# An edge pass with compare and scaling operands in PSUM, and boundary-row work of a chunk spread over later steps

**Profile.** One profiled execution on the slowest core, in us unless ns is written; L12 is line 12 of the kernel. 1 busy time (PEld: TensorE's weight loads), 2 busy tenths in 40 slices (PEclk: granted clock), 3 DMA queues, 4 the chain that ended last, 5 costly groups with the idle time before them and its releaser, 6 DMA issues. The chain is left out here.

```text
span 2132.7 us, 26122 instructions
## 1 busy us (share of the span) xinstructions
PE 1796.8 (84%) x7604; PEld 1244.6 (58%) x7605; DVE 1121.6 (53%) x3166; ACT 1020.1 (48%) x2372; POOL 585.1 (27%) x549
## 2 busy tenths in 40 slices
PE   1159999999577888888877854899989999999998
PEld 1054344444454656565655633677778777877777
DVE  4858788887465867676766652645452000311011
ACT  0035455555254556555564543445446454554442
POOL 2500000000777777777777700000000000000000
PEclk7569999999677778888787987999999999999999
DMA  4215555555545556465655523433324333363432
GB/s 125 80 14 169 172 192 188 194 195 200 174 130 140 153 146 174 140 174 139 175 162 141 145 70 126 133 104 119 104 64 139 111 111 118 92 210 124 136 124 59
DMA packets 285459, 291.32 MB, mean 137 GB/s; under 512 B 88753, under 2 KB 248182, under 8 KB 285046
## 3 DMA queue, kind: packets, MB, share of 16 engines
q1 hardware_dynamic: 235094, 186.23, 28.4%
q0 software_dynamic: 24192, 67.12, 12.1%
q10 hardware_dynamic: 26016, 36.15, 4.7%
HBM read 201.92 MB, written 87.48 MB: 136 GB/s over the span
## 5 line engine op out<-in xcount | busy, mean ns | idle before, releaser
L1125 POOL DMA_INDIRECT work<-feat_tab,fidx_i x504 | 541.5, 1074 | 586.9 <-issue 584.5
L2027 PE MATMUL PS<-a_pe,y_hi 128*128 128x512 f32 (+2 forms) x1440 | 555.8, 392 | 33.6 <-ACT a_pe L1924 33.6
L2027 PE MATMUL PS<-a_pe,y_lo 128*128 128x512 f32 (+2 forms) x1440 | 535.9, 378 | 0.0
L1924 ACT ACTIVATE a_pe<-a_in 128x1536 fp32r<-128x1536 f16 (+1 forms) x240 | 329.5, 1377 | 341.4 <-PE PS L2027 328.4
L2027 PEld LDWEIGHTS PS<-a_pe,y_hi 128*128 128x128 f32 (+1 forms) x1440 | 273.6, 190 | 103.1 <-ACT a_pe L1924 35.2
L1185 ACT ACTIVATE work<-work 128x64 f32<-128x64 f32 x1344 | 325.1, 332 | 0.0
L1330 PE MATMUL PS<-work,stg 128*128 128x260 f32 x1008 | 313.3, 464 | 4.0 <-ACT work L1185 2.3
L2027 PEld LDWEIGHTS PS<-a_pe,y_lo 128*128 128x128 f32 (+1 forms) x1440 | 273.7, 190 | 55.0 <-issue 6.7
L1330 PEld LDWEIGHTS PS<-work,stg 128*128 128x128 f32 x1008 | 221.4, 231 | 66.0 <-issue 21.1
L255 DVE TENSOR_SCALAR side<-iota_c,work 128x512 f16<-128x512 f16 x705 | 244.8, 347 | 0.0
L1270 PE MATMUL PS<-wbuf,hT 128*128 128x512 f32 x480 | 226.8, 595 | 0.0
(11 more groups left out here) (253 smaller groups left out, 1689.0 us busy)
## 6 DMA issues: line engine op xcount, KB each, us to landing
a_in<-a_tab SPq DMA_DIRECT2D x210, 384.0 KB, 3.2
feat_tab<-stg ACTq DMA_DIRECT2D x120, 260.0 KB, 2.1
a_tab<-side SPq DMA_DIRECT2D x235, 128.0 KB, 1.8
stg<-dst_tab SPq DMA_DIRECT2D x42, 384.0 KB, 3.8
work<-feat_tab,fidx_i POOLq DMA_INDIRECT x504, 3.1
h_tab<-outs SPq DMA_DIRECT2D x42, 130.0 KB, 2.1
h_tab<-outs SPq DMA_DIRECT2D x8, 520.0 KB, 3.9
stg<-h_tab SPq DMA_DIRECT2D x8, 520.0 KB, 3.9
```

Of the source, the lines that this page charges most:

```text
L1125: pool.indirect_dma_start(out=ring[:, s, 0:FE], out_offset=None, in_=feat_tab[:, :], in_offset=bass.IndirectOffsetOnAxis(ap=idx, axis=0)). ...
L1924: act.activation(a_pe[:, load % A_PE, :, 0:n], a_in[:, load % A_IN, :, 0:n], ACT.Copy).then_inc(s_conv, 1)
L2027: mm = pe.matmul(SUMS(ug, n)[:, f, :], y[0:rows_of, kb, f * P:(f + 1) * P], a_pe[0:rows_of, load % A_PE, kb % KB, 0:n], start=(kb == 0 and ...
```

**Timings so far.**

| | before |
|---|---|
| median of 3 runs | 2140.43 us |
| profiled execution, its time | 2134.54 us |
| its span | 2132.7 us |
| busy PE / DVE / ACT / POOL, whole span | 1796.8 / 1121.6 / 1020.1 / 585.1 us |
| busy PE / DVE / ACT / POOL, 560 to 1260 us | 558.24 / 473.91 / 386.81 / 521.28 us |
| granted TensorE clock, 560 to 1260 us | 0.81 |
| `part` on TensorE after 1256 us: L1363, L1369, L1375 | 1.06, 5.38, 3.72 us, with ScalarE in between 16.8 us from one L1363 to the next |

**Task.**

```python
# 3750 nodes, 63750 edges sorted by dst, 256 features, 8 edge types, 4 heads of 64
h = jnp.maximum(_layernorm(x), 0.0)
feat_all = einsum('ni,rhid->rnhd', h, conv_weights)      # earlier stage: feat_tab
e   = leaky_relu(el[type, src] + er[type, dst])          # edge pass from here
ex  = exp(e - segment_max(e, dst)[dst])
att = segment_sum(ex / segment_sum(ex, dst)[dst] * feat_all[type, src], dst)
x   = x + att + h_bias
h = jnp.maximum(_layernorm(x), 0.0)                      # boundary rows of a chunk
h = h @ W_in + b_in
y = h @ W_agg[0]                                         # and the last stage's first operand
# last stage: 3 layers  h = relu(segment_sum(h[src]) / deg @ W_agg[l] + h @ W_self[l] + b)
# return x + (h @ W_out + b_out)
```

**Modification.** A copy of `iota_w`, a 1.0 and the weights of the first 4 tiles are put in the unused bank 4 of PSUM, and the one-hot compares and VectorE's scaling read them there. The turned compare becomes a scalar_tensor_tensor that multiplies by the 1.0. ScalarE takes the exponential of the first 4 tiles' weights once more, into PSUM. On VectorE the second quarter's compare moves behind the scaling. `part` is cut on TensorE (`turn_rows`, `input_rows`, `next_rows`, behind the steps two, three and four after the chunk's end) and on ScalarE (`turned`, `input_kept`, `rows_kept`, within the steps three, four and five after it); VectorE's `part` stays in one piece one step after the end, with ScalarE's `root`. The new semaphore for the constants is left out below.

```diff
--- before.py
+++ after.py
@@ -1037,6 +1037,8 @@
         carried = sb("carried", [1, RW])
         pad_row = sb("pad_row", [1, FE])
         rden = sb("rden", [P, 4, H])
+        IOTA_PS, ONE_PS = PS[:, 4, 0:P], PS[:, 4, P:P + 1]
+        WEIGHT_PS = PS[:, 4, 2 * P:2 * P + QT * H].rearrange("p (t h) -> p t h", h=H)
         V_PS, A_PS, F_PS = PS[0:UH, CHB, 0:P], PS[0:1, CHB, 128:128 + UH], PS[0:1, CHB, 176:176 + UH]
         CD_PS, BACK_PS, ROW_PS = PS[0:UH, CHB, 224:226], PS[:, CHB, 0:UH], PS[0:1, CHB, 226:226 + FE]
         by_head = lambda a: a.rearrange("p (h t) -> p h t", h=H)
...
@@ -1093,16 +1096,17 @@
 
             return s // G, s % G
 
-        def walk(eng, step, part, begin):
+        def ended(s, steps):
+            return CHUNK_END.index(s - steps) if s - steps in CHUNK_END else None
+
+        def walk(eng, step, part, begin, behind, finish):
 
             with when(eng, 3):
                 begin(False)
                 for s in range(SUBS):
                     step(s // G, s % G, last=(s == SUBS - 1))
-                    if s - 1 in CHUNK_END:
-                        part(CHUNK_END.index(s - 1))
-                part(NC - 1)
-                part(NC)
+                    behind(s)
+                finish()
             with when(eng, 2):
                 def turn(i):
                     for j in range(G):
@@ -1174,6 +1178,7 @@
                 def weigh(i, j):
                     tiles = ring[:, j * U:(j + 1) * U, F:FE]
                     act.wait_ge(s_bk, num(i, j, 1, 1))
+                    act.activation(WEIGHT_PS, by_head(BACK_PS)[:, :, 0:QT].rearrange("p h t -> p t h"), ACT.Exp)
                     act.activation(tiles, by_head(BACK_PS).rearrange("p h t -> p t h"), ACT.Exp).then_inc(s_ex, 1)
                     act.activation(fac[:, 0:H], fac_x[:, 0:H], ACT.Exp).then_inc(s_fx, 1)
 
@@ -1202,7 +1207,9 @@
                     nxt = after(i, j, 1)
                     for half in range(2):
                         scale(i, j, 2, half)
-                    if not isinstance(i, int):
+                    if isinstance(i, int):
+                        between(i * G + j)
+                    else:
                         for q in range(NQT):
                             index(i, j, q)
                     if not last:
@@ -1223,7 +1230,7 @@
                     act.wait_ge(s_vr, 4 * c + 4)
                     act.activation(std[:, 0, :], mv[:, 0, :, 1], ACT.Sqrt, bias=eps_c[:, :]).then_inc(s_sd2, 1)
 
-                def rest(c):
+                def input_kept(c):
                     act.wait_ge(s_wi, c + 1)
                     for f in range(K2):
                         act.activation(k2(h0)[:, f, :], BOUND[:, f, :], ACT.Identity, bias=bin_c[:, f:f + 1]
@@ -1231,6 +1238,8 @@
                     for f in range(K2):
                         act.activation(hT[:, f, c * CW:(c + 1) * CW], BOUND[:, f, :], ACT.Identity,
                                        bias=bin_c[:, f:f + 1]).then_inc(s_h0, 1)
+
+                def rows_kept(c):
                     act.wait_ge(s_t3, c + 1)
                     act.activation(mid.rearrange("p (j n) -> p j n", j=2), BOUND, ACT.Copy).then_inc(s_tb, 1)
 
@@ -1241,7 +1250,29 @@
                     if c < NC:
                         root(c)
                     if not first:
-                        rest(c - 1)
+                        input_kept(c - 1)
+                        rows_kept(c - 1)
+
+                def between(s):
+                    if ended(s, 3) is not None:
+                        turned(ended(s, 3))
+                    if ended(s, 4) is not None:
+                        input_kept(ended(s, 4))
+                    if ended(s, 5) is not None:
+                        rows_kept(ended(s, 5))
+
+                def behind(s):
+                    if ended(s, 1) is not None:
+                        root(ended(s, 1))
+
+                def finish():
+                    turned(NC - 2)
+                    input_kept(NC - 2)
+                    root(NC - 1)
+                    rows_kept(NC - 2)
+                    turned(NC - 1)
+                    input_kept(NC - 1)
+                    rows_kept(NC - 1)
 
                 def begin(dynamic):
                     if dynamic:
@@ -1252,7 +1283,7 @@
                     for half in range(2):
                         scale(0, 0, 1, half)
 
-                walk(act, step, part, begin)
+                walk(act, step, part, begin, behind, finish)
 
             @block.tensor
             def _(pe):
@@ -1352,16 +1383,15 @@
                     if inside(*far):
                         er_of(*far)
 
-                def part(c):
-                    if c == 0:
-                        return
-                    d = c - 1
+                def turn_rows(d):
                     pe.wait_ge(s_hn, 4 * d + 4)
                     pe.wait_ge(s_tb, d + 1)
                     for b in range(4):
                         for k in range(K2):
                             mm = pe.transpose(BOUND[:, k, b * P:(b + 1) * P], hn[:, b, k * P:(k + 1) * P], ident[:, :])
                     mm.then_inc(s_t2, 1)
+
+                def input_rows(d):
                     pe.wait_ge(s_ht, d + 1)
                     pe.wait_ge(s_w, 16 * 4)
                     for f in range(K2):
@@ -1369,6 +1399,8 @@
                             mm = pe.matmul(BOUND[:, f, :], win[:, k, f * P:(f + 1) * P], k2(mid)[:, k, :],
                                            start=(k == 0), stop=(k == K2 - 1))
                     mm.then_inc(s_wi, 1)
+
+                def next_rows(d):
                     pe.wait_ge(s_h0, 4 * d + 4)
                     for b in range(4):
                         for k in range(K2):
@@ -1376,6 +1408,24 @@
                                            k2(h0)[:, k, b * P:(b + 1) * P], wag[:, 0, k, :],
                                            start=(k == 0), stop=(k == K2 - 1))
                     mm.then_inc(s_t3, 1)
+
+                def part(c):
+                    if c > 0:
+                        turn_rows(c - 1)
+                        input_rows(c - 1)
+                        next_rows(c - 1)
+
+                def behind(s):
+                    if ended(s, 2) is not None:
+                        turn_rows(ended(s, 2))
+                    if ended(s, 3) is not None:
+                        input_rows(ended(s, 3))
+                    if ended(s, 4) is not None:
+                        next_rows(ended(s, 4))
+
+                def finish():
+                    part(NC - 1)
+                    part(NC)
 
                 def begin(dynamic):
                     er_of(0, 0)
@@ -1389,7 +1439,7 @@
 
                 pe.wait_ge(s_fe, 2 * 4 * NBLK)
                 pe.wait_ge(built.evicted, NREAL)
-                walk(pe, step, part, begin)
+                walk(pe, step, part, begin, behind, finish)
 
             @block.vector
             def _(dve):
@@ -1415,13 +1465,18 @@
                         window_dve(dve, w + k, k)
                     w += many
 
+                dve.wait_ge(built.evicted, NREAL)
+                dve.tensor_copy(IOTA_PS, iota_w[:, :]).then_inc(s_ip, 1)
+                dve.memset(ONE_PS, 1.0).then_inc(s_ip, 1)
+                dve.wait_ge(s_ip, 2)
+
                 tiles_of = lambda i, j, q, n: bass.ds(num(i, j, U, q * QT), n)
 
                 def make_turned(i, j):
                     dve.wait_ge(s_db, num(i, j, 16, 16))
                     dve.wait_ge(s_er, num(i, j, 1, 1))
-                    dve.tensor_scalar(onehotT, dst_b, nodeid[:, bass.ds(num(i, j, 1, 0), 1)], None, ALU.is_equal
-                                      ).then_inc(s_oT, 1)
+                    dve.scalar_tensor_tensor(onehotT, dst_b, nodeid[:, bass.ds(num(i, j, 1, 0), 1)],
+                                             ONE_PS.to_broadcast([P, U * P]), ALU.is_equal, ALU.mult).then_inc(s_oT, 1)
 
                 def select(i, j):
                     c = Chain(dve, s_kp, num(i, j, 2, 0))
@@ -1496,7 +1551,7 @@
                 def onehots(i, j, q):
                     dve.wait_ge(s_gat, num(i, j, NQT, q + 1))
                     dve.tensor_tensor(
-                        onehot[:, q * QT:(q + 1) * QT, :], iota_w[:, :].unsqueeze(1).to_broadcast([P, QT, P]),
+                        onehot[:, q * QT:(q + 1) * QT, :], IOTA_PS.unsqueeze(1).to_broadcast([P, QT, P]),
                         dstloc[:, tiles_of(i, j, q, QT)].unsqueeze(2).to_broadcast([P, QT, P]), ALU.is_equal
                     ).then_inc(s_oh, 1)
 
@@ -1504,7 +1559,7 @@
                     dve.wait_ge(s_ex, num(i, j, 1, 2))
                     tiles = slice(j * U, j * U + QT)
                     rows = ring[:, tiles, 0:F].rearrange("p u (h d) -> p u h d", h=H)
-                    dve.tensor_tensor(rows, rows, ring[:, tiles, F:FE].unsqueeze(3).to_broadcast([P, QT, H, D]), ALU.mult
+                    dve.tensor_tensor(rows, rows, WEIGHT_PS.unsqueeze(3).to_broadcast([P, QT, H, D]), ALU.mult
```

(54 more changed lines are left out.)

**After the run.** New time over old: 0.9846, so faster.

The changed kernel took 2107.45 us as the median of 8 runs (2102.42 to 2108.93), against 2140.66 us for the kernel before in the same sessions (2132.61 to 2145.77). The ratio is 0.9846, with a 95% interval of 0.9829 to 0.9862: 33 us faster. Two more executions of the changed kernel are on record and not in the median: the profiled one with 2111.95 us and one with 2116.37 us.

A forecast was written before the change was run, and what follows sets the result against it. GpSimd's issue of the gathers was taken to bound the edge pass. Boundary steps 564 us against 561, 12 saved in other steps, 8 at the end, 15 to 25 if pieces hide: likeliest 30 us less, 2110 us, range 2083 to 2130.

The forecast's parts named there:

- the shorter end: Behind the last step: one chunk fewer is left, and of its 16.8 us 8 are counted as saved.
- the chain: Edge pass, work through VectorE and TensorE: 12.0 us a step when catching up, growing by 1.4 us to 13.4.
- up to 60 us by gathers alone: Edge pass: a step's 12 gathers fall from 16.5 to about 15.0 us, saving up to 60 us over 42 steps.
- the 34 steps that hold six boundaries: Edge pass: 456 + 108 = 564 us for these steps, against 561 us before.
- a third to a half of TensorE's pieces: Boundary work on TensorE: if this share hides in waits, 15 to 25 us more are saved.
- about 9 us a boundary: TensorE's boundary pieces, behind single steps: they add to VectorE's 9.6 us instead of overlapping, about 18 us.
- put at 1.65 us: Turned compare on VectorE, each step: it loses its fast form and goes from 1.01 to about 1.65 us.
- priced at 0.67 us: Second quarter's compare on VectorE, each step: it no longer hides behind ScalarE's exponentials, costing 0.67 us.
- the 13.4 that were predicted: Edge pass, one step's work through VectorE and TensorE: 12.0 us grown by 1.4 us.
- The first eight steps: The 8 steps outside the 34 with boundaries: they run at the gathers' rate and save 12 us.
- The strongest way to the other side: Edge pass: VectorE and TensorE work grows 2.5 us a step, no piece hides, and sets the pass: about 2160 us.

**Why the prediction was right in its total, and where its terms were not.**

The prediction said 2110 us, in a range of 2083 to 2130; the changed kernel took 2107.45 us, 33 us less than before (ratio 0.9846, 0.9829 to 0.9862).

**The main cause is the place of VectorE's operands.** With the operands in SBUF and all else as changed the kernel took 2126.78 us, 19.3 us more; the kernel before with the spreading alone took 2127.07 us. With the operands in PSUM and the boundary work in one piece it took 2094.08 us, 44.8 us less than the kernel before and 13.4 us less than with the whole change. So the operands give most of the gain and the shorter end adds some 7 us. The spreading takes back 20.7 us in the steps with boundaries: 9.0 us in the steps that now hold the first chunk's pieces, the price of the shorter end, and 11.7 us over the five boundaries after them.

**The mechanism held.** The prediction read from the trace that GpSimd's gathers bound the edge pass, and that a gather is lengthened if it starts under a compare that reads SBUF alone. With the change the mean gather went from 1.077 to 0.948 us, and 2 of 483 gathers took over 1.05 us instead of 128 of 484. With the same compare of 1.81 us reading its 1.0 from SBUF, the gather under it took 1.63 us; reading it from PSUM, 0.94 us. The Trainium skill, page "SBUF — State Buffer", section "Who interferes with whom", says that VectorE and GpSimd share one pair of ports as an exclusive lock, and that a VectorE instruction with at most one SBUF input and outside the two-port modes does not contend; the traces agree (49 gathers started under the compare of 512 elements with its iota row in PSUM, and none took over 0.95 us). The same section says that a VectorE instruction with both inputs in SBUF contends with a GpSimd instruction that reads SBUF, and infers that a tensor_tensor leaves the writing of DMA descriptors alone. A gather takes its row numbers from SBUF, and one that started under such a tensor_tensor of 0.69 us took 1.27 us, as the first sentence has it; the inference is neither shown nor contradicted by that.

**That the chain would eat a part of it held.** Of "up to 60 us by gathers alone" 33 came. The prediction put the 34 steps that hold six boundaries at 564 us if no piece hides, against 561 us in the kernel before; the traces have 563.8 us against 564.3. In that stretch the gathers no longer bind: GpSimd waited 50.4 us for room in the ring, after 2.4 us in the kernel before. The step that failed is the one behind it, that a third to a half of TensorE's pieces would hide in waits and save 15 to 25 us more. Almost nothing hid: the three steps with a chunk's pieces took 49.8 us in the mean, 10.6 us more than three of the steps with none, and the pieces were busy for 12.2 us.

**Terms that were mis-sized.**
- TensorE's pieces were put at about 9 us a boundary. They were busy for 12.2 us (27.6 us of W_in's products, 36.8 of W_agg's and 9.1 of transposes over six chunks). In the kernel before they already took 10.9 us within the pass. What grew is W_agg's product: 3.72 us each time in the kernel before, where the one in the lines below ran at a granted clock of 1.00, and 5.1 to 6.6 us within the changed pass, at 0.55 to 0.72; 1.00 is the upper of TensorE's two levels (2.4 GHz), 0.5 the lower (1.2 GHz). W_in's product took 5.1 to 5.3 us before and 3.7 to 6.2 us changed. Timeline of the kernel before, then of the changed one:

```profile
791.97 3.72 PE L1375 MATMUL PS<-wbuf,stg 128*128 128x256 f32 x16 [2.51 <-ACT hT L1232]
```

```profile
1202.60 6.62 PE L1407 MATMUL PS<-wbuf,stg 128*128 128x256 f32 x16
```

- The turned compare was put at 1.65 us and lasted 1.80. The prediction counted the slower form as part of 1.4 us a step, but it is the dearest piece of the change: with the fast form back the kernel took 2086.53 us, 20.9 us less, though the gathers then got longer again (0.986 us).
- The second quarter's compare was priced at 0.67 us a step for standing behind the scaling. Put ahead of it, the kernel took the same 2107.45 us (2098.94 to 2118.59), with 8.7 us less in the steps with boundaries by the trace, where the price would make 21. The steps without boundary work took 13.1 us in the mean (10.5 to 14.4), near the 13.4 that were predicted.
- The first eight steps were to save 12 us and saved 19.8. I had priced them with the mean gather of the whole pass, 1.077 us; between 590 and 690 us it was 1.110 us, 17 us a step. Also, in the kernel before one gather of the first step took 3.44 us.
- The end was to be 8 us shorter and was 6.6 us shorter.

The prediction's own terms do not add up to its 30 us: 12 and 8 less 3 are 17 us, and with the hidden pieces 32 to 42. The traces have 22.6 us, nearer the sum without hiding. The total thus came out near in part by luck: a saving that did not come (the hidden pieces) stood against one that was larger (the first steps), and 10 us of the measured gain are in none of the two traces that were compared.

**The strongest way to the other side**, a chain that grows by 2.5 us a step with no piece hidden, was half true: almost no piece hid, but a step without boundary work grew by only about 1.1 us (13.1 us in the mean, against the 12.0 that the prediction read from two steps of the kernel before).

**What to carry to other kernels.**

Where GpSimd issues DMAs and is the bound, look at the gathers that are longer than the rest and at what VectorE runs when they start: an operand moved to PSUM can end that at no cost in VectorE's instruction (0.686 us against 0.684 for the compare of 512 elements), but a form of the instruction that is slower takes it back as soon as the bound moves to VectorE. Before a piece of work is spread over later steps, ask which wait it will stand in: six chunks' pieces cost 0.5 us over five chunks' in one piece while the gathers were long, and 20.7 us once they were short. A bound that is removed also hides what the rest costs: with the operands in SBUF and in PSUM the spread kernel took the same 526 us in the steps with boundaries, once held by the gathers and once by VectorE and TensorE. The two halves of a change are worth less together than apart when the first removes the idle time that the second was to use (10.6 us for the spreading alone, 44.8 for the rest of the change alone, 33 for both).

**What the runs showed of the hardware.**

A gather lengthened by a VectorE operation under which it had started ended 0.80 to 0.83 us after that operation, in all but a few cases. With the compare of 1.81 us in SBUF: 614.88 and 615.70 us; with the compare of 0.69 us: 626.46 and 627.28 us. An undisturbed gather takes 0.95 us in all, so it looks as if nearly all of its work began once VectorE was done.

Not every operation on SBUF alone does this: 53 gathers that started under the tensor_reduce of 0.84 us, in the changed kernel and in the one with its operands in SBUF, took at most 0.95 us.

The two forms of the turned compare act differently on a gather that has already started. With the operands in SBUF, the scalar_tensor_tensor began up to 0.5 us after the gather in 28 cases and lengthened none (0.95 us at 612.82, with the compare from 613.07 us). The tensor_scalar, in the three kernels that have it, began so in 68 cases and lengthened 65 of them, and these gathers ended 0.11 to 0.14 us after it. Timeline of the kernel before:

```profile
822.03 1.60 POOL L1125 DMA_INDIRECT work<-feat_tab,fidx_i  x1 [0.30 <-issue]
822.51 1.00 DVE L1423 TENSOR_SCALAR stg<-stg,nodeid 128x1536 f32<-128x1536 int16 x1
```

A gather thus seems to have an early part that both forms hold up and a later one that only the tensor_scalar does; what the parts are is not shown.

Reading an operand from PSUM cost VectorE nothing where the instruction stayed the same: the compare of 512 elements took 0.686 us on average (0.684 before), the scaling 1.221 us (1.226).
